# Loads of the second channel chunk: one block to a unit over units 0 to 6 of the output projection, in place of seven at unit 0

**Profiler page.** The page is one execution under the profiler, slowest core; times in us unless marked ns, Lnnn a source line. Parts: engine busy times, 40 slices in busy tenths (PEclk is TensorE's granted clock), DMA queues, the critical chain, the costliest instruction groups (busy, mean ns, idle before and its releaser), DMA issues.

```text
span 3393.4 us, 46430 instructions; the slowest of 8 cores (3386.8 to 3393.4 us)
## 1 busy us (share of the span) xinstructions
PE 3188.9 (94%) x14289; PEld 1426.7 (42%) x14580; DVE 2514.2 (74%) x3416; ACT 1064.6 (31%) x1151; POOL 334.9 (10%) x495
## 2 busy tenths in 40 slices
PE   6799999999998997879999999999999999999996
PEld 2344444444443443334444444444444444444442
DVE  4777787777785676667777897777788877767775
ACT  3566666666651122112122110112321111101124
POOL 3000000000000110110010002101200000120010
PEclk8899999999999998999999999999999999999998
DMA  9248999989857899665687888644733542362253
GB/s 150 49 84 120 138 138 111 116 99 111 104 145 230 251 250 283 226 217 123 131 204 224 182 181 242 169 112 155 246 129 134 198 175 87 123 243 88 87 204 132
DMA packets 165374, 542.24 MB, mean 160 GB/s; under 512 B 16144, under 2 KB 67600, under 8 KB 129168
## 3 DMA queue, kind: packets, MB, share of 16 engines
q0 software_dynamic: 52384, 290.48, 43.4%
q1 hardware_dynamic: 112752, 248.77, 22.3%
HBM read 512.97 MB, written 179.31 MB: 204 GB/s over the span
## 4 chain that ended last, share of the span: by engine, by line
PE 77%; DVE 8%; issue 5%; DMA 5%; ACT 3%; POOL 1%; SPq 1%; DVEq 0%; another core or an unknown queue 0%; ACTq 0%; POOLq 0%
PE pp L751 49%; PE pp L659 25%; DMA XA<-eoL 2%; DMA atb<-ats 1%; PE pp L759 1%; POOL o L422 1%; PE pp L684 1%; DMA parts<-pbuf 1%; DVE sb L1365 1%; DMA rbuf<-parts 1%; DVE tb L1317 1%; ACT sqb L1038 0%; ACT sqb L1035 0%; DVE W__60 L1172 0%; DMA ln<-x 0%
## 5 line engine op out<-in xcount | busy, mean ns | idle before, releaser
L659 PE MATMUL pp<-ln,slab 128*128 128x512 bf16 x3949 | 880.0, 380 | 30.5 <-DVE ln L1099 20.6
L659 PEld LDWEIGHTS pp<-ln,slab 128*128 128x128 bf16 x4032 | 395.1, 98 | 505.0 <-issue 31.6
L751 PE MATMUL pp<-XA,W 128*128 128x512 bf16 x1757 | 429.5, 385 | 44.6 <-DVE tb L1317 37.2
L751 PE MATMUL pp<-XA,wr 128*128 128x512 bf16 x1754 | 424.5, 382 | 19.8 <-DMA XA<-eoL 6.2
L1001 ACT ACTIVATE tb<-pp 128x512 f32<-128x512 f32 x176 | 104.6, 594 | 917.0 <-PE pp L751 884.1
L1110 DVE SCALAR_TENSOR_TENSOR cbuf<-pp,chanv_s,cbuf 128x1021 f32<-128x1021 f32 (+2 forms) x192 | 246.0, 1281 | 148.7 <-ACT cbuf L948 134.9
L751 PEld LDWEIGHTS pp<-XA,W 128*128 128x128 bf16 x1792 | 173.8, 99 | 270.6 <-issue 76.8
L751 PEld LDWEIGHTS pp<-XA,wr 128*128 128x128 bf16 x1792 | 176.1, 98 | 234.1 <-issue 27.6
L751 PE MATMUL pp<-XB,W 128*128 128x512 bf16 x1004 | 248.7, 389 | 25.0 <-DVE tb L1317 23.3
L751 PE MATMUL pp<-XB,wr 128*128 128x512 bf16 x1004 | 243.6, 382 | 18.4 <-DVE XB L1389 10.1
L1186 DVE TENSOR_TENSOR W<-wr 128x2048 bf16<-128x2048 bf16 x176 | 214.1, 1217 | 0.0
(11 more groups left out here) (150 smaller groups left out, 3890.5 us busy)
## 6 DMA issues: line engine op xcount, KB each, us to landing
wr<-w8s POOLq DMA_DIRECT2D x144, 1024.0 KB, 5.4
parts<-pbuf SPq DMA_DIRECT2D x48, 1024.0 KB, 8.2
rbuf<-parts SPq DMA_DIRECT2D x96, 512.0 KB, 5.9
w8s<-wf POOLq DMA_DIRECT2D x72, 512.0 KB, 11.5
wr<-wo16s POOLq DMA_DIRECT2D x32, 1024.0 KB, 8.1
slab<-win POOLq DMA_DIRECT2D x32, 512.0 KB, 9.7
slab<-wgt POOLq DMA_DIRECT2D x32, 512.0 KB, 13.0
wo16s<-wout POOLq DMA_DIRECT2D x16, 1024.0 KB, 16.0
```

Source lines behind the costliest of these rows:

```text
L659: last = t.matmul(pp[pj][:, s * HW:(s + 1) * HW], slab[:, col + k * 128:col + (k + 1) * 128], bk(ln1[h], 2 * k + s), start=(k == 0), stop= ...
L751: last = t.matmul(bnk, wt[:, col + k * 128:col + (k + 1) * 128], block(p, k), start=(start and k == 0), stop=(stop and k == 7), skip_group ...
```

**Old kernel.**

| what | value |
|---|---|
| median of 3 runs | 3397.25 us (3396.38 to 3405.38) |
| the profiled execution: its time, its span | 3394.9 us, 3393.4 us (core 4) |
| spans of the 8 cores | 3386.8 to 3393.4 us |
| PE busy, share of the span | 3188.9 us, 94% |
| DVE, ACT, POOL busy | 2514.2, 1064.6, 334.9 us |
| PE's share of the chain that ended last | 77% |
| longest wait of PE within 980 to 1120 us, cores 0, 2, 4, 6, 7 | 11.1, 12.0, 12.5, 11.6, 11.8 us |

**Task.**

```python
# layer 0: x = x + layernorm(attn(layernorm(x)));  x = x + layernorm(ffn(layernorm(x)))
def attn(h):                                    # INNER = 4096
    proj = h @ in_proj_w.T
    gate = sigmoid(h @ gate_proj_w.T)
    X = silu(conv4(proj) + conv_b)
    dt = softplus(einsum(X, dt_w) + dt_b)
    states = scan(exp(dt * A), dt * Bp * X)     # along the tokens
    combined = (Cp * states + Dp * X) * gate
    return combined @ out_proj_w.T              # the output projection
```

**Change tried.** The seven loads of XB for the first half of the tokens leave the place after the slots. They go into the loop over the units, at the head of iterations 0 to 6, one in each, in the order of the products: P5, P4, P1, P6, P3, P2, P7. The wait for the last slot's `combined` (`v_comb`), which guards the memory of four of the blocks, now stands ahead of the second one. The blocks are first read in unit 8.

```diff
@@ -497,12 +497,7 @@
             for p in (P3, P2, P7):
                 load_xa(p, cx_h[0, 0, p])
             stored(SLOT_OF[(31, 0)] + 1)
-            for p in range(3):
-                load_xb(p, cx_h[0, 1, p])
             store_quad(NS - 1)
-            y.wait_ge(v_comb, NS)
-            for p in range(3, 7):
-                load_xb(p, cx_h[0, 1, p])
 
             def ring_load(a):
@@ -565,6 +560,10 @@
+                if n < 7:
+                    if n == 1:
+                        y.wait_ge(v_comb, NS)
+                    load_xb((P5, P4, P1, P6, P3, P2, P7)[n], cx_h[0, 1, (P5, P4, P1, P6, P3, P2, P7)[n]])
                 if 8 <= n < 15:
                     y.wait_ge(tp, 7 * n)
```

**Outcome.** Change in run time: -0.38%.

| | before | after |
|---|---|---|
| median of 20 runs | 3405.89 us (3389.8 to 3897.95) | 3389.03 us (3379.85 to 3729.24) |
| ratio after to before | | 0.9962, interval [0.9949, 0.9974] |
| profiled execution: time, span of the slowest core | 3394.9, 3393.4 us | 3391.73, 3390.2 us |
| spans of the 8 cores in it | 3386.8 to 3393.4 us | 3368.8 to 3390.2 us |
| from the issue of the last three XA loads to the first store of `ats`, median of 8 cores | 134.9 us | 120.5 us |

The change makes the kernel faster by 0.38%, 12.9 us of 3397. The medians of 20 hold executions in which one die ran at a lower granted clock (8 of 20 before, 4 of 20 after), which the ratio leaves out; without them the medians are 3396.8 and 3386.0 us.

A forecast was written before the change was run, and what follows sets the result against it. The prediction took TensorE to bound the kernel there, stopped once by a store. 12 us of wait plus 1.5 us of clock, less 0.5 us remaining, made 13 us less: 3384 us, range 3379 to 3391.

The forecast's parts named there:

- The cause is the one forecast: Unit 0's store, issued behind four XB loads, takes 20.5 us against a median 8.9; TensorE waits 12.47 us.
- Six of the seven loads taken from ahead of the store: At unit 0's store, the change removes six of seven XB loads from ahead; issue comes some 2 us sooner.
- What remains of TensorE's wait, at most 1 or 2 us: At unit 0's store, landing at the edge of the 10 us allowed leaves at most 1 or 2 us of wait.
- The six other stores, each with a load beside it, would stay hidden within 10 us plus 4 of slack: Next six unit stores: one 1 MB load beside each stays hidden, with 10 us plus 4 us before TensorE waits.
- The matmuls slowed by the clock behind the gap, 1.5 us: In the 5 us after TensorE's gap, granted clock 0.50 loses half of 2.97 us of matmuls, 1.5 us.
- 13 us taken off 3397.25 us: Whole kernel: the summed gain of 13 us gives a predicted time of 3384 us, range 3379 to 3391.
- The way it could have ended slower: Stores 0 to 6 each dragged to 20.5 us: 42 us lost against 13 gained, 3426 us; slower by over 0.3%: 0.04.

**Why the prediction was near in the stage and off in the time of the slowest core.**

**The cause is the one forecast.** Before, the store of unit 0's partial result was issued behind four 1 MB loads of XB and took 18.7 to 20.5 us; VectorE could not refill `pbuf`, and TensorE stood still for 11.1 to 12.5 us. With the loads spread it takes 8.9 to 11.4 us and TensorE waits 0 to 1.15 us. This accounts for the 0.38% that the change gained. Call the stage the time from the issue of the last three XA loads to the first store of `ats`, so units 0 to 7 and part of unit 8. Spreading only the four loads gave the same stage (120.4 us against 120.5, before 134.9), and putting all seven ahead of the store lengthened it to 141.8.

**"Six of the seven loads taken from ahead of the store": three counted too many.** Three of them had been issued at 1009 us, 28 us ahead of the store, and had landed in at most 19.6 us. Leaving them where they were cost nothing in the stage.

**What remains of TensorE's wait, at most 1 or 2 us:** 0 to 1.15 us, well sized. **The six other stores, each with a load beside it, would stay hidden within 10 us plus 4 of slack:** they did, as the view of waits shows no other wait of TensorE for a store through unit 7. That it takes the spreading for this was not in the prediction: with the four loads in one burst behind the store, the next unit's store took 17.8 to 21.8 us and TensorE waited 3.6 to 7.6 us.

**The matmuls slowed by the clock behind the gap, 1.5 us, were sized too small.** Take the wait from the stage on each core, and 123.0 us are left before and 120.3 after (medians): 2.7 us went with the slower matmuls. The forecast had read only the 5 us behind the gap, at a granted clock of 0.50, so near the lower level of 1.2 GHz. But the slow stretch ran on: the next 8 matmuls, from 1065.18, still took 2.59 us where they take 1.89 at the full clock. So the stage gained 14.4 us and not 13.

**The step that failed is the last: 13 us taken off 3397.25 us, the median of three runs, to give 3384 us with a range up to 3391.** It took three runs for the kernel's time, and put at nothing what single cores lose by themselves in an execution. The longer series has a median of 3405.89 us for the same kernel, 8.6 us more; the ratio of 0.9962 on that gives 3392.9 us, above the range, though the median of the changed kernel's 20 runs, 3389.03 us, lies in it. Of those runs before, 12 of 20 lay between 3389.8 and 3407.4 us with a median of 3396.8, which agrees with the base, and 8 lay over 3470. In the later rounds the base did not hold: 22 of 32 runs of the kernel before had a median of 3407.4 us, 10 us over it, with the median core at 3390.3 us, where the profiled execution had 3390.0. So what had moved was the slowest core and not the median one. A range up to some 3395 was called for, as 16 of the changed kernel's 20 runs lay between 3379.85 and 3393.88 us; only the three runs of before could have warned: 3396.38, 3397.25 and 3405.38 us are 9 us apart.

What a single core loses shows in the profiled execution after. Two cores came to the output projection 10 to 15 us late, as VectorE waited 15 to 17 us for a 128 KB store of the slots and TensorE 11.7 us behind it (9.8 on the other core). That store took 46.45 us, while GpSimd's queue had 83.2% of the DMA engines' time. So core 4 gained 21.9 us of its span against before, but the slowest core only 3.2. Over the executions the median core gained 15.9 us (3390.3 to 3374.4, the first of these from the later rounds with the experiments), and the slowest core of the changed kernel lay 10.2 us above its median core, with 4 to 20 us from one execution to the next. The kernel before had 15.2 us there, with 4 to 28, so the change did not bring this in. That these stalls have nothing to do with the change is further argued from where they lie, 500 us ahead of the first moved load; no run took them away.

**That 12.9 us were gained and 13 forecast is in part luck.** The stage gained 14.4 us and the median core 15.9; the time of the slowest core shows less of it, as its own delays are drawn anew in each execution.

**The way it could have ended slower** (the load beside each store drags every store to 20.5 us) did not happen: with the loads spread no store of units 0 to 7 took over 11.4 us.

**What to carry to other kernels.**

A bulk prefetch with much slack, issued just ahead of a store that a single buffer waits for, costs the store its bytes; look for the store whose landing is far above its median, and at what was issued in the microseconds before it, on any queue. Another queue need not help: here the queues took turns by packets, and the one with the small rows got few bytes. Move the prefetch behind the store and spread it, one piece to a period: moving it alone passed the wait on to the next store. And when a metric is the slowest of eight cores, predict the median core's gain, and then widen the range by what single cores lose at random.

**What the runs showed of the hardware.**

- Two hardware queues with work shared the DMA engines packet by packet, and not by bytes: with the four loads on ScalarE's queue that one moved 370 packets (2.67 MB) and SyncE's 340 (0.35 MB) in the same 10 us. So a second queue gave no way around: the store behind the 1 KB rows took 18.1 to 22.0 us, and 18.7 to 20.5 us with the loads on its own queue.
- GpSimd's queue takes part in the same way: before the change, from 1047 to 1053 us on core 4, the load of the weights moved 122 packets (0.97 MB) and SyncE's queue 128 (0.92 MB).
- A store issued ahead of the same 4 MB took 5.2 to 7.1 us: transfers issued later hardly held it up.
- The clock's cost behind a gap hardly depends on its length: 2.7 us behind 11 to 12.5 us of idle, about 2 us behind 16 to 21 us (stage less wait 122.3 us against 120.3), while the waits of 2.4 us left the clock as it was.
- The longest store of 128 KB in the slots took 32 to 49 us on every core, before and after the change. TensorE stood still for it only on the two cores where VectorE's wait for such a store reached 15 us; with 9.2 us or less on the others it did not. In the 10 us from 504 us on the slowest core after the change GpSimd's queue moved 305 packets (1.28 MB) and SyncE's 303 (0.31 MB).
